# Expert tiles of 64 rows, two experts side by side in a block, with their weights copied to a fixed place first

## The chip, the cores and the metric

The kernel runs on one core of one Trainium2 chip. The metric is the device time of one execution in microseconds (us). Three runs of the kernel before took 737.65, 740.65 and 736.37 us; the median is 737.65.

A core has TensorE (matrix multiplies), VectorE, ScalarE and GpSimd (elementwise work; GpSimd also builds the indirect DMAs), and SyncE, which here issues most of the ordinary DMAs. They run independently and wait for one another by semaphores.

## The reference

One transformer layer on x of shape (4, 512, 128), float32: attention with 16 heads, then a mixture of experts, each with a residual and a layer norm. Only the second part is touched by the change.

```python
logits = flat @ router_w.T + router_bias          # flat: 2048 tokens x 128; 32 experts
scores = softmax(logits)
topk_scores, topk_idx = top_k(scores, 4)
topk_scores = topk_scores / topk_scores.sum(-1)
h = silu(einsum('nd,ehd->neh', flat, gate_w)) * einsum('nd,ehd->neh', flat, up_w)
expert_out = einsum('neh,edh->ned', h, down_w)    # hidden width 128
out = (take_along_axis(expert_out, topk_idx) * topk_scores).sum(1)
out = out + silu(flat @ sgate_w.T) * (flat @ sup_w.T) @ sdown_w.T
x = layernorm(x + out)
```

There are 2048 x 4 = 8192 pairs of a token and an expert. How many of them an expert gets depends on the data.

## The kernel before

**Attention** (to about 528 us) works through 32 slots, one per batch and pair of heads. In it the routing of batches 0 to 2 is interleaved. The change does not touch it.

**Routing and rows in DRAM.** For each token and choice, GpSimd scatters a row of 144 words (the token's 128 values, its gate, and the number of its place in the output) to the DRAM tensor `rows`, in which each expert has a region of its own (`scatter_rows`, L1361). The regions were cleared before. So each expert's tokens lie together, in a number that only the chip knows.

**Shared experts** (528 to 580 us): `shared_up`, `shared_silu`, `shared_mult`, `shared_down`. In between, VectorE and TensorE make the table of tiles: `count_tiles` rounds each expert's count up to tiles of 128 rows, `table_sum` sums them, `find_tiles` gives for each tile its expert, its first row and how many rows are real, `table_spread` and `keep_tables` put the first two as integers on one partition (`table_int`). `trash` holds for every row beyond the count a place in the output tensor that nobody reads.

**The expert loop** (580 to 707 us) runs over 96 tiles of 128 rows, taken as 48 pairs q. At most 8192/128 + 32 = 96 tiles are needed. The weights of all 32 experts lie in SBUF (`experts`, loaded from 528 us on). Per pair:

- SyncE reads the first rows from the table into registers (L345) and loads two tiles from `rows` to `x_tile` (L352), up to seven pairs ahead, limited by `e_scaled`.
- TensorE: `e_turn` transposes the tiles (L628); ScalarE evicts them (`e_take`, L832). `e_up` multiplies them with gate and up weights of the pair's two experts (L636); the weights are the moving operand and are addressed by registers, which TensorE loads every four pairs (L670). ScalarE applies silu (`e_act`, L838), VectorE multiplies (`e_mult`, L1235), `e_turn_hidden` transposes (L647), ScalarE evicts (`e_take_hidden`, L846), `e_down` multiplies with the down weights (L656).
- VectorE's `e_scale` makes the output places (`y_idx`, L1244), multiplies by the gates (L1246) into one of four buffers `y_tile`, and waits first for the DMAs that last read this buffer.
- GpSimd scatters the two tiles to `choices` (L1402), one indirect DMA each.

The loops are software pipelined, and each engine's program order is fixed. TensorE in iteration q: `e_up(q)`, `e_down(q-2)`, `e_turn(q+2)`, `e_turn_hidden(q-1)` (L668 to L682). ScalarE: `e_act(q)`, `e_take(q+2)`, `e_take_hidden(q-1)` (L849 to L855). VectorE: `e_mult(g)`, `e_scale(g-2)` (L1251 to L1255). Buffers between stages are double.

**The end** (707 to 735 us): SyncE gathers `choices` by token, the four choices are summed with the residual, and the last layer norm is applied and stored.

Of the kernel before, what the change touches and what calls it, by code (L numbers as in the profile page):

```python
# [24 lines left out]
P = 128  # L25
# [12 lines left out]
EXPERT_TILES = 96  # L38
TILE_PAIRS = EXPERT_TILES // 2
# [3 lines left out]
AHEAD = 7  # L43
SCATTERS = 3
FILLS = EXPERTS * REGION // P * ROW // FILL
ROUTE_COLS = 3 * P + 5 * EXPERTS + 4
# [10 lines left out]
def layer_program(nc, x, gamma, beta, wqk, wv, wout, bout, rope, router_w, router_b, route, places, shared_w,  # L57
                  expert_w, rows, choices, out):
    with ExitStack() as ctx:
# [62 lines left out]
        part_no = route_sb[:, SCALARS:SCALARS + 1]  # L122
        table_add = route_sb[:, SCALARS + 1:SCALARS + 4]
        trash_rows = route_sb[:, SCALARS + 4:SCALARS + 4 + P]
# [19 lines left out]
        below = sb("below", [P, 2, EXPERTS])  # L144
        table_parts = sb("table_parts", [P, 3, EXPERTS])
        table = sb("table", [P, 3])
        table_bufs = q_sin[:].rearrange("p a n -> p (a n)")
        table_diag = table_bufs[:, 0:3 * P].rearrange("p (c n) -> p c n", c=3)
        unreal = table_bufs[:, 3 * P:4 * P]
        trash = table_bufs[:, 4 * P:5 * P].bitcast(I32)  # L150
        table_int = sb("table_int", [1, 2 * P], I32)
# [9 lines left out]
        y_idx = sb("y_idx", [P, 4, 2], U32)  # L161

# [58 lines left out]
        rows_cleared = sem("rows_cleared")  # L221
        rows_filled, rows_full = sem("rows_filled"), sem("rows_full")
# [72 lines left out]
        def _(sp):  # L295
# [48 lines left out]
            for n in range(EXPERT_TILES // 8):  # L344
                _, starts = nc.values_load_multi_w_load_instructions(  # L345
                    table_int[0:1, P + 8 * n:P + 8 * n + 8], engines=[mybir.EngineType.SP], min_val=0,
                    max_val=EXPERTS * REGION - P, skip_runtime_bounds_check_because=IN_RANGE)
                for i, start in enumerate(starts, 8 * n):
                    q, a = i // 2, i % 2
                    if a == 0:  # L350
                        positive(sp, e_scaled, q - AHEAD + 1)
                    sp.dma_start(x_tile[:, q % AHEAD, a, :].bitcast(I32), rows[bass.ds(start, P), :]).then_inc(x_tile_in[q % AHEAD], 16)  # L352

            for n in range(4):
                sp.wait_ge(y_out[n], 32 * (TILE_PAIRS // 4))
# [13 lines left out]
        def _(pe):  # L369
# [227 lines left out]
            def table_spread():  # L597

                pe.wait_ge(t_spread, 1)
                nc.tensor.matmul(psum[:, MISC_1, 0:3 * P], all_ones, table_diag.rearrange("p c n -> p (c n)"),  # L600
                                 start=True, stop=True).then_inc(t_wide, 1)
# [21 lines left out]
            def e_turn(q):  # L623

                pe.wait_ge(x_tile_in[q % AHEAD], 32 * (q // AHEAD + 1))
                positive(pe, e_taken, q - 1)
                for a in range(2):
                    mm = nc.tensor.transpose(psum[:, E_TURN[q % 2], a * P:(a + 1) * P], x_tile[:, q % AHEAD, a, 0:D], ident[:])  # L628
                mm.then_inc(e_turned, 1)

            def e_up(q, e):

                pe.wait_ge(e_taken, q + 1)
                positive(pe, e_hidden, q - 1)
                for a in range(2):
                    mm = nc.tensor.matmul(psum[:, E_GATE_UP[q % 2], a * 2 * HIDDEN:(a + 1) * 2 * HIDDEN],  # L636
                                          xT_e[:, q % 2, a * P:(a + 1) * P],
                                          experts[:, bass.ds(e[a], 1), 0:2, :].rearrange("p o m n -> p (o m n)"),
                                          start=True, stop=True)
                mm.then_inc(e_gated, 1)  # L640

            def e_turn_hidden(q):

                pe.wait_ge(e_hidden, q + 1)
                positive(pe, e_hiddenT, q - 1)
                for a in range(2):
                    mm = nc.tensor.transpose(psum[:, E_HIDDEN[q % 2], a * P:(a + 1) * P],  # L647
                                             hidden_e[:, q % 2, a * P:(a + 1) * P], ident[:])
                mm.then_inc(e_hidden_turned, 1)

            def e_down(q, e):

                pe.wait_ge(e_hiddenT, q + 1)
                positive(pe, e_scaled, q - 1)
                for a in range(2):
                    mm = nc.tensor.matmul(psum[:, E_DOWN[q % 2], a * D:(a + 1) * D], hiddenT_e[:, q % 2, a * P:(a + 1) * P],  # L656
                                          experts[:, bass.ds(e[a], 1), 2, :].rearrange("p o n -> p (o n)"),
                                          start=True, stop=True)
                mm.then_inc(e_downed, 1)
# [5 lines left out]
            for n in range(4):  # L665
                pe.wait_ge(experts_in[n], 16)
            expert_of = {}
            for q in range(-2, TILE_PAIRS + 2):  # L668
                if q % 4 == 0 and q < TILE_PAIRS:
                    _, loaded = nc.values_load_multi_w_load_instructions(  # L670
                        table_int[0:1, 2 * q:2 * q + 8], engines=[mybir.EngineType.PE], min_val=0,
                        max_val=EXPERTS - 1, skip_runtime_bounds_check_because=IN_RANGE)
                    for i in range(4):
                        expert_of[q + i] = loaded[2 * i:2 * i + 2]
                if 0 <= q < TILE_PAIRS:
                    e_up(q, expert_of[q])
                if q >= 2:
                    e_down(q - 2, expert_of.pop(q - 2))
                if q + 2 < TILE_PAIRS:
                    e_turn(q + 2)  # L680
                if 1 <= q <= TILE_PAIRS:
                    e_turn_hidden(q - 1)  # L682
# [3 lines left out]
        def _(act):  # L686
# [162 lines left out]
            for q in range(-2, TILE_PAIRS + 1):  # L849
                if 0 <= q < TILE_PAIRS:  # L850
                    e_act(q)
                if q + 2 < TILE_PAIRS:
                    e_take(q + 2)
                if q >= 1:
                    e_take_hidden(q - 1)  # L855
# [8 lines left out]
        def _(dve):  # L864
# [305 lines left out]
            def count_tiles():  # L1170

                dve.wait_ge(t_turned, 1)
                chain(nc.vector.tensor_scalar(tiles_int[:], psum[0:EXPERTS, MISC_1, 0:P], float(P - 1), None, ALU.add))
                chain(nc.vector.tensor_scalar(tiles_int[:], tiles_int[:], 7, None, ALU.arith_shift_right))
                nc.vector.tensor_scalar(tiles_of_e[:], tiles_int[:], 1.0, None, ALU.max).then_inc(t_counted, 1)

            def find_tiles():

                dve.wait_ge(t_summed, 1)
                sums = psum[:, MISC_0, 0:2 * EXPERTS]  # L1180
                nc.vector.tensor_scalar(below[:].rearrange("p c e -> p (c e)"), sums, part_no, None, ALU.is_le)
                chain(nc.vector.tensor_scalar(table_parts[:, 2, :], psum[:, MISC_0, 0:EXPERTS], float(P), None, ALU.mult))
                nc.vector.tensor_tensor(table_parts[:, 1, :], region_of, table_parts[:, 2, :], ALU.subtract)
                nc.vector.tensor_copy(table_parts[:, 0, :], expert_no)
# [66 lines left out]
            for g in range(TILE_PAIRS + 2):  # L1251
                if g < TILE_PAIRS:
                    e_mult(g)
# [247 lines left out]
```

## Time and profile before

| | |
|---|---|
| median of 3 runs | 737.65 us |
| the profiled execution's own time | 736.62 us |
| its span, first to last instruction | 734.8 us |
| TensorE busy | 637.7 us (87%) |
| VectorE busy | 498.5 us (68%) |
| ScalarE busy | 385.9 us (53%) |
| GpSimd busy | 495.8 us (67%) |
| mean granted TensorE clock | 0.960 of 2.4 GHz |

"Busy" is the time in which an engine executed something. The shares are averages over stages with different limits. PE is TensorE, PEld its weight loads, DVE is VectorE, ACT ScalarE, POOL GpSimd, SP SyncE; a q behind the name is the engine's instruction queue. A float32 matmul appears as two records with a weight load each. Tiles have the names of the buffers in which they lie: `headT` is `y_tile`, `probsT` is `x_tile`, `q_sin` holds the table, `arena` the expert weights, and `qk_swap` the four buffers of the expert loop. A timeline row gives start, duration, engine, line, operation, output<-input, and in brackets the idle time before it with its releaser.

### The profile page before, as it was taken

Reading aid. Unit: us, or ns where it says so; the run is one execution under the profiler, and the core shown is the slowest. Engines: PE = TensorE matmul, PEld = TensorE weight load, DVE = VectorE, ACT = ScalarE, POOL = GpSimd, SP = SyncE. Lnnn points to the kernel's source line nnn. Section 1 sums busy time; section 2 is a strip of 40 time slices with the busy share of each in tenths; the row PEclk is TensorE's granted clock in tenths of the full one; section 3 lists DMA queues with packets and bytes.
Section 4 is the critical chain, followed back from the end, with each engine's and each line's share of the span. In section 5 each row is a group of like instructions: output and inputs, shape, how many; then the busy total and the mean of one; then the engine's idle time right before and its main releaser. Section 6 shows DMA issues by size and latency. Waiting matters only on the chain. (4 is left out here: it accounts for less than half of the span.)

```text
span 734.8 us, 13032 instructions
## 1 busy us (share of the span) xinstructions
PE 637.7 (87%) x3981; PEld 398.2 (54%) x3981; DVE 498.5 (68%) x1239; ACT 385.9 (53%) x944; POOL 495.8 (67%) x470
## 2 busy tenths in 40 slices
PE   3679999999999999999999999999989998888500
PEld 2345565555555555555655555555455686667400
DVE  6837787777787997787889777798675343333217
ACT  2536665566755656675566657565441354444303
POOL 4599677656765555798887788772726277777752
PEclk9979999999999999999999999999999999999955
DMA  6336644564444645512111121110361243333243
GB/s 225 101 122 230 204 145 151 187 216 165 144 155 159 217 163 168 191 44 64 42 42 42 49 67 42 42 42 5 116 293 50 77 132 111 111 115 108 72 171 143
DMA packets 58565, 90.41 MB, mean 123 GB/s; under 512 B 9985, under 2 KB 27521, under 8 KB 57345
## 3 DMA queue, kind: packets, MB, share of 16 engines
q1 hardware_dynamic: 32592, 39.76, 19.0%
q10 hardware_dynamic: 20784, 38.80, 14.6%
q0 software_dynamic: 5120, 11.02, 4.1%
q8 instruction: 34, 0.56, 0.3%
q14 instruction: 35, 0.28, 0.1%
HBM read 22.96 MB, written 49.81 MB: 99 GB/s over the span
## 5 line engine op out<-in xcount | busy, mean ns | idle before, releaser
L745 ACT ACTIVATE arena<-psum,neg_max 128x512 f32<-128x512 f32 x256 | 173.7, 684 | 183.4 <-DVE neg_max L948 183.4
L948 DVE TENSOR_REDUCE neg_max<-psum 128x1 f32<-128x512 f32 x256 | 164.8, 685 | 94.3 <-PE psum L395 93.4
L409 PE MATMUL psum<-ident,arena 128*128 128x128 f32 x1024 | 140.6, 281 | 2.0 <-ACT probsT L764 2.0
L424 PE MATMUL psum<-probsT,arena 128*64 128x512 f32 x512 | 138.0, 618 | 0.0
L409 PEld LDWEIGHTS psum<-ident,arena 128*128 128x128 f32 x1024 | 110.3, 141 | 50.8 <-issue 40.0
L1402 POOL DMA_INDIRECT choices<-headT,y_idx x96 | 91.9, 958 | 42.0 <-issue 28.4
L1316 POOL TENSOR_TENSOR qk_flat<-qk_flat,rope_sb 128x512 f32<-128x512 f32 x31 | 39.6, 1279 | 79.9 <-DMA qk_swap<-qk_flat 79.9
L956 DVE COPY probsT<-psum 128x512 f32<-128x512 f32 x128 | 87.0, 680 | 3.0 <-PE psum L409 2.9
L1333 POOL TENSOR_TENSOR qk_lo<-qk_flat,qk_hi 128x512 fp32r<-128x512 f32 x63 | 80.8, 1283 | 4.9
L764 ACT ACTIVATE probsT<-psum 128x512 f32<-128x512 f32 x128 | 76.1, 595 | 4.8 <-PE psum L409 4.8
L395 PE MATMUL psum<-qk_hi,qk_lo 64*128 64x512 f32 x256 | 64.2, 497 | 14.1 <-POOL qk_lo L1333 7.9
L1361 POOL DMA_INDIRECT rows<-x_rows,slot_idx x64 | 62.2, 972 | 20.1 <-issue 17.0
L974 DVE SCALAR_TENSOR_TENSOR x_tok<-psum,inv_sum,x_tok 128x128 f32<-128x128 f32 x256 | 71.4, 341 | 4.8 <-PE psum L508 4.7
L395 PEld LDWEIGHTS psum<-qk_hi,qk_lo 64*128 64x128 f32 x256 | 24.5, 186 | 83.7 <-issue 46.4
L1330 POOL TENSOR_TENSOR qk_hi<-qk_flat,ones_c 128x512 fp32r<-128x512 f32 x63 | 66.2, 1051 | 0.1
L1312 POOL TENSOR_TENSOR qk_flat<-qk_flat,qk_swap 128x512 f32<-128x512 f32 x31 | 40.0, 1291 | 26.7 <-DMA qk_swap<-q_sin 26.6
L636 PE MATMUL psum<-arena,qk_swap 128*128 x192 | 52.5, 398 | 1.7 <-ACT qk_swap L832 1.1
L395 PE MATMUL psum<-qk_lo,qk_hi 64*128 64x512 f32 x256 | 51.3, 396 | 0.0
L395 PE MATMUL psum<-qk_hi 64*128 64x512 f32 x256 | 51.2, 395 | 0.0
L745 ACT ACTIVATION_READ_ACCUMULATOR arena<-psum,neg_max 128x1 f32 x256 | 50.4, 197 | 0.0
L1244 DVE TENSOR_TENSOR y_idx<-probsT,q_sin 128x2 uint32<-128x2 int32 x48 | 7.6, 158 | 60.8 <-DMA choices<-headT,y_idx 60.8
L1319 POOL TENSOR_TENSOR qk_flat<-qk_flat,qk_swap 128x512 f32<-128x512 f32 x32 | 40.9, 1278 | 9.0 <-DMA qk_swap<-q_sin 6.6
(147 smaller groups left out, 1028.4 us busy)
## 6 DMA issues: line engine op xcount, KB each, us to landing
rows<-shared_sb ACTq DMA_DIRECT2D x36, 1024.0 KB, 6.8
qk_swap<-q_sin SPq DMA_DIRECT2D x128, 64.0 KB
qk_swap<-qk_flat SPq DMA_DIRECT2D x124, 64.0 KB
probsT<-rows SPq DMA_DIRECT2D x96, 72.0 KB, 1.9
arena<-in_expert_w SPq DMA_DIRECT2D x4, 1536.0 KB, 12.4
arena<-choices SPq DMA_DIRECT2D x4, 1024.0 KB, 7.9
choices<-headT,y_idx POOLq DMA_INDIRECT x96
wqk_raw<-in_wqk SPq DMA_DIRECT2D x8, 128.0 KB, 4.2
```

Source lines behind the costliest of these rows:

```text
L395: mm = nc.tensor.matmul(psum[:, (2 * c + a) % SCORE_BANKS, :], left[HALF_ROWS[a]], right[HALF_ROWS[a]], start=(n == 0), stop=(n == 2))
L409: mm = nc.tensor.transpose(psum[:, (TURN_A, TURN_B)[a], i * P:(i + 1) * P], probs[:, 2 * (p % 2) + a, i, j * P:(j + 1) * P], ident[:])
L424: mm = nc.tensor.matmul(psum[HALF_ROWS[a], MIX, :], v_sb[:, j, pair // TILES, col:col + HEAD_DIM], probsT[:, n % 2, a, :], start=(j == 0), ...
L745: nc.scalar.activation(probs[:, 2 * (s % 2) + a, j, :], psum[:, u % SCORE_BANKS, :], ACT.Exp, bias=neg_max[:, s % 2, a, j:j + 1], accum_ou ...
L764: nc.scalar.activation(probsT[:, n % 2, 0, :], psum[:, TURN_A, :], ACT.Copy).then_inc(probsT_a_done, 1)
L948: nc.vector.tensor_reduce(neg_max[:, s % 2, a, j:j + 1], psum[:, u % SCORE_BANKS, :], AX_X, ALU.max, negate=True).then_inc(maxed, 1)
L956: nc.vector.tensor_copy(probsT[:, n % 2, 1, :], psum[:, TURN_B, :]).then_inc(probsT_b_done, 1)
L974: ins = nc.vector.scalar_tensor_tensor(x_tok[:, n, :], psum[:, (MISC_0, MISC_1)[a], i * P:(i + 1) * P], inv_sum[:, p % 2, a, i:i + 1], x_t ...
L1330: nc.gpsimd.tensor_tensor(high, flat, ones_c[:, 0:1].broadcast_to([P, SEQ]), ALU.mult)\
L1333: nc.gpsimd.tensor_tensor(qk_lo[:, p % 2, m, :], flat, high.bitcast(F32), ALU.subtract)\
L1361: nc.gpsimd.indirect_dma_start(out=rows, out_offset=bass.IndirectOffsetOnAxis(ap=slot_idx[:, b % 2, i, k:k + 1], axis=0), in_=x_rows[:, i, ...
L1402: nc.gpsimd.indirect_dma_start(out=choices, out_offset=bass.IndirectOffsetOnAxis(ap=y_idx[:, q % 4, a:a + 1], axis=0), in_=y_tile[:, q % 4 ...
```

## The change

Tiles have 64 rows. The most that can be needed is 8192/64 + 32 = 160, which are put in twos into 80 blocks of 128 rows, and these in twos into 40 groups. A block's halves can belong to different experts: rows 0 to 63 to one, 64 to 127 to the other.

- SyncE issues four loads of 64 rows per group. GpSimd scatters two blocks of 128 rows per group as before, so 80 indirect DMAs instead of 96.
- The transposes, silu, product, scale and evictions work on two blocks of 128, as before on two tiles.
- `e_up` and `e_down` become four matmuls each: a stationary operand of 64 columns, output on one half of PSUM's partitions.
- Their weights no longer come from `experts` by register. For each group, ScalarE copies the three matrices of each block's first expert and VectorE those of the second to `staged[g % 4]`, two copies of 128x384 float32 each. Both engines read the expert numbers into registers, eight per two groups. TensorE reads no registers any more, and waits in `e_up` for both engines' copies.
- ScalarE copies two groups ahead (`stage_first(g+2)` at the end of iteration g), VectorE one (`stage_second(g+1)` at the end of iteration g).
- The table is made for two halves per block, with more and smaller operations on VectorE and three matmuls in `table_spread` instead of one. The pad of `choices` shrinks.

```diff
-EXPERT_TILES = 96
-TILE_PAIRS = EXPERT_TILES // 2
+HALF_TILE = P // 2
+BLOCKS = (TOP_K * BATCH * SEQ // HALF_TILE + EXPERTS) // 2
+GROUPS = BLOCKS // 2
...
+        staged = [buf[:, 0:4 * 3 * HIDDEN].rearrange("p (q a m n) -> p q a m n", q=2, a=2, m=3)
+                  for buf in (rope_sb[:].rearrange("p a b n -> p (a b n)"), x_rows[:].rearrange("p i k n -> p (i k n)"),
+                              xT[:].rearrange("p b n -> p (b n)"), normed_tok[:].rearrange("p n d -> p (n d)"))]
...
-                    q, a = i // 2, i % 2
-                    if a == 0:
-                        positive(sp, e_scaled, q - AHEAD + 1)
-                    sp.dma_start(x_tile[:, q % AHEAD, a, :].bitcast(I32), rows[bass.ds(start, P), :]).then_inc(x_tile_in[q % AHEAD], 16)
+                    g, blk, a = i // 4, i // 2 % 2, i % 2
+                    if i % 4 == 0:
+                        positive(sp, e_scaled, g - AHEAD + 1)
+                    sp.dma_start(x_tile[HALF_ROWS[a], g % AHEAD, blk, :].bitcast(I32),
+                                 rows[bass.ds(start, HALF_TILE), :]).then_inc(x_tile_in[g % AHEAD], 16)
...
+            def e_up(g):
+
+                pe.wait_ge(e_taken, g + 1)
+                pe.wait_ge(first_staged, g + 1)
+                pe.wait_ge(second_staged, g + 1)
+                positive(pe, e_hidden, g - 1)
+                for blk in range(2):
+                    for a in range(2):
+                        at = blk * P + a * HALF_TILE
+                        mm = nc.tensor.matmul(psum[HALF_ROWS[a], E_GATE_UP[g % 2], blk * 2 * HIDDEN:(blk + 1) * 2 * HIDDEN],
+                                              xT_e[:, g % 2, at:at + HALF_TILE],
+                                              staged[g % 4][:, blk, a, 0:2, :].rearrange("p m n -> p (m n)"),
+                                              start=True, stop=True)
                 mm.then_inc(e_gated, 1)
...
+                for blk in range(2):
+                    for a in range(2):
+                        at = blk * P + a * HALF_TILE
+                        mm = nc.tensor.matmul(psum[HALF_ROWS[a], E_DOWN[g % 2], blk * D:(blk + 1) * D],
+                                              hiddenT_e[:, g % 2, at:at + HALF_TILE],
+                                              staged[g % 4][:, blk, a, 2, :], start=True, stop=True)
                 mm.then_inc(e_downed, 1)
...
-            for q in range(-2, TILE_PAIRS + 2):
-                if q % 4 == 0 and q < TILE_PAIRS:
-                    _, loaded = nc.values_load_multi_w_load_instructions(
-                        table_int[0:1, 2 * q:2 * q + 8], engines=[mybir.EngineType.PE], min_val=0,
-                        max_val=EXPERTS - 1, skip_runtime_bounds_check_because=IN_RANGE)
...
+            for g in range(-2, GROUPS + 2):
+                if 0 <= g < GROUPS:
+                    e_up(g)
+                if g >= 2:
+                    e_down(g - 2)
+                if g + 2 < GROUPS:
+                    e_turn(g + 2)
+                if 1 <= g <= GROUPS:
+                    e_turn_hidden(g - 1)
...
+            def stage_first(g, e):
+
+                positive(act, e_downed, g - 3)
...
+                for blk in range(2):
+                    ins = nc.scalar.activation(staged[g % 4][:, blk, 0, :, :].rearrange("p m n -> p (m n)"),
+                                               experts[:, bass.ds(e[2 * blk], 1), :, :].rearrange("p o m n -> p (o m n)"),
+                                               ACT.Copy)
+                ins.then_inc(first_staged, 1)
...
+            for g in range(-2, GROUPS + 1):
+                if 0 <= g < GROUPS:
+                    e_act(g)
+                if g + 2 < GROUPS:
+                    e_take(g + 2)
+                if g >= 1:
+                    e_take_hidden(g - 1)
+                if g + 2 < GROUPS:
+                    if g % 2 == 0:
+                        _, loaded = nc.values_load_multi_w_load_instructions(
...
+                    stage_first(g + 2, expert_of.pop(g + 2))
...
+                for a in range(2):
+                    nc.vector.tensor_scalar(below[:, 0, a, :], started, half_no[:, a:a + 1], None, ALU.is_le)
+                    nc.vector.tensor_scalar(below[:, 1, a, :], ended, half_no[:, a:a + 1], None, ALU.is_le)
...
+                for a in range(2):
+                    ins = nc.vector.tensor_tensor(table_parts[:, :, a, :], choice[:],
+                                                  below[:, 0, a:a + 1, :].broadcast_to([P, 3, EXPERTS]), ALU.mult)
...
                 for c in range(3):
-                    ins = nc.vector.tensor_scalar(table_diag[:, c, :], ident[:], table[:, c:c + 1], None, ALU.mult)
+                    for a in range(2):
+                        ins = nc.vector.tensor_scalar(table_diag[:, c, a, :], ident[:, 0:BLOCKS], table[:, c, a:a + 1], None,
+                                                      ALU.mult)
...
+            def stage_second(g, e):
+
+                positive(dve, e_downed, g - 3)
...
+                for blk in range(2):
+                    ins = nc.vector.tensor_copy(staged[g % 4][:, blk, 1, :, :].rearrange("p m n -> p (m n)"),
+                                                experts[:, bass.ds(e[2 * blk + 1], 1), :, :].rearrange("p o m n -> p (o m n)"))
+                ins.then_inc(second_staged, 1)
...
-            for g in range(TILE_PAIRS + 2):
-                if g < TILE_PAIRS:
+            for g in range(-1, GROUPS + 2):
+                if 0 <= g < GROUPS:
                     e_mult(g)
                 if g >= 2:
                     e_scale(g - 2)
+                if g + 1 < GROUPS:
+                    if g % 2 == 1:
+                        _, loaded = nc.values_load_multi_w_load_instructions(
...
+                    stage_second(g + 1, expert_of.pop(g + 1))
...
-            for q in range(TILE_PAIRS):
+            for q in range(GROUPS):
                 pool.wait_ge(e_scaled, q + 1)
```

## Rows read from the trace of the kernel before

**Rows 1.** Chain of waits, summed by line: share of the span

```profile
by line: POOL choices L1402 12.0%; issue 4.4%; PE psum L536 1.7%; PE psum L524 1.3%; PE psum L521 1.2%; DMA choices<-headT,y_idx 0.7%; DMA arena<-choices 0.7%; DVE x_tok L890 0.7%; DVE stats L867 0.6%; PE psum L636 0.4%; DVE x_tok L893 0.4%
```

**Rows 2.** Groups of instructions, 560 to 734.8 us: busy, mean ns | idle, releasers

```profile
L1402 POOL DMA_INDIRECT choices<-headT,y_idx x96 | 91.9, 958 | 42.0 <-issue 28.4 <-DVE headT L1246 13.6
```

**Rows 3.** Line L1402: min/median/max ns, first and last start us

```profile
L1402 POOL DMA_INDIRECT choices<-headT,y_idx x96: 954/958/967, 586.4 to 706.3; - x96
```

**Rows 4.** Timeline, 589 to 592 us: start us, us, engine, line, operation

```profile
589.37 0.73 PEld L636 LDWEIGHTS psum<-arena,qk_swap 128*128 128x128 f32 x4
...
590.55 0.38 ACT L838 ACTIVATE qk_swap<-psum 128x256 f32<-128x256 f32 x1 [0.42 <-PE psum L636]
...
590.96 0.42 DVE L1235 TENSOR_TENSOR qk_swap<-psum,qk_swap 128x256 f32<-128x256 f32 x1 [0.92 <-ACT qk_swap L838]
...
591.14 0.73 PEld L636 LDWEIGHTS psum<-arena,qk_swap 128*128 128x128 f32 x4
...
591.31 0.15 DVE L1244 TENSOR_TENSOR y_idx<-probsT,q_sin 128x2 uint32<-128x2 int32 x1
591.37 0.42 DVE L1246 TENSOR_TENSOR headT<-psum,probsT 128x256 f32<-128x256 f32 x1
```

**Rows 5.** Timeline of VectorE near 543 us

```profile
543.35 0.23 DVE L1033 TENSOR_SCALAR picked<-marked 128x128 f32<-128x128 f32 x1
```

**Rows 6.** Groups of VectorE over the span

```profile
L937 DVE CAST qk_hi<-qk_flat 128x512 fp32r<-128x512 f32 x1 | 0.4, 428 | 0.0
```

**Rows 7.** Timeline near 643 us

```profile
642.96 0.42 DVE L1246 TENSOR_TENSOR headT<-psum,probsT 128x256 f32<-128x256 f32 x1
...
643.62 0.58 PEld L656 LDWEIGHTS psum<-arena,qk_swap 128*128 128x128 f32 x4 [0.39 <-issue]
```

**Rows 8.** Line L670 on TensorE's queue

```profile
L670 PEldq TENSOR_LOAD <-table_int x12: 588/592/805, 580.3 to 679.5; - x12
```

**Rows 9.** Timeline, 526 to 528 us

```profile
526.47 0.23 PEld L424 LDWEIGHTS psum<-probsT,arena 128*64 128x64 f32 x4 [0.74 <-ACT probsT L764]
...
527.62 0.60 ACT L736 ACTIVATE headT<-psum 128x512 f32<-128x512 f32 x1 [1.81 <-PE psum L424]
```

**Rows 10.** Timeline of TensorE, 300 to 303.5 us

```profile
300.83 1.09 PE L409 MATMUL psum<-ident,arena 128*128 128x128 f32 x8
301.85 1.08 PE L424 MATMUL psum<-probsT,arena 128*64 128x512 f32 x4
302.86 0.50 PE L395 MATMUL psum<-qk_hi,qk_lo 64*128 64x512 f32 x2
```

**Rows 11.** Stretch of TensorE: length, busy (instructions), granted clock, DMA share, GB/s

```profile
628.00:652.00 24.00, 21.09 (x117) 0.87 0.39 115
```

**Rows 12.** Line L636, 640 to 660 us: min/median/max ns

```profile
L636 PE MATMUL psum<-arena,qk_swap x32: 379/379/635, 640.0 to 658.0; 128*128 x32
```

**Rows 13.** Line L352 on SyncE's queue

```profile
L352 SPq DMA_DIRECT2D probsT<-rows x96: 332/333/1192, 575.7 to 682.3; - x96
```

**Rows 14.** Timeline, 329 to 332 us

```profile
329.41 1.15 POOL L1361 DMA_INDIRECT rows<-x_rows,slot_idx  x1 [0.92 <-issue]
...
329.67 1.11 DVE L879 TENSOR_SCALAR normed_tok<-x_tok,mean_var,std 128x128 f32<-128x128 f32 x4
```

**Rows 15.** Timeline near 453 us

```profile
452.86 2.26 DVE L879 TENSOR_SCALAR normed_tok<-x_tok,mean_var,std 128x128 f32<-128x128 f32 x4
```

**Rows 16.** Timeline, 556 to 582 us

```profile
560.67 0.68 DVE L1192 TENSOR_SCALAR q_sin<-ident,table 128x128 f32<-128x128 f32 x3
...
561.27 0.68 DVE L1160 TENSOR_TENSOR qk_flat<-psum,qk_flat 128x512 f32<-128x512 f32 x1
...
562.05 0.19 PEld L536 LDWEIGHTS psum<-shared_sb,qk_flat 128*128 128x128 f32 x1 [0.24 <-DVE qk_flat L1160]
...
580.76 0.66 ACT L832 ACTIVATE qk_swap<-psum 128x256 f32<-128x256 f32 x2 [4.64 <-PE psum L628]
581.27 0.73 PEld L636 LDWEIGHTS psum<-arena,qk_swap 128*128 128x128 f32 x4 [0.57 <-issue]
```

More of the change, by code:

```diff
@@ L621, in _ @@
                     table_spread()
[L623 to L628, printed above, removed]
-                mm.then_inc(e_turned, 1)
[L631 to L639, printed above, removed]
-                mm.then_inc(e_gated, 1)
@@ L642, in e_turn_hidden, with e_turn @@
[L642 to L648, printed above, removed]
-                mm.then_inc(e_hidden_turned, 1)
[L651 to L658, printed above, removed]
+            def e_turn(g):
+                pe.wait_ge(x_tile_in[g % AHEAD], 64 * (g // AHEAD + 1))
+                positive(pe, e_taken, g - 1)
+                for blk in range(2):
+                    mm = nc.tensor.transpose(psum[:, E_TURN[g % 2], blk * P:(blk + 1) * P], x_tile[:, g % AHEAD, blk, 0:D],
+                                             ident[:])
+                mm.then_inc(e_turned, 1)
@@ new lines, in e_turn_hidden, with e_down @@
+            def e_turn_hidden(g):
+                pe.wait_ge(e_hidden, g + 1)
+                positive(pe, e_hiddenT, g - 1)
+                for blk in range(2):
+                    mm = nc.tensor.transpose(psum[:, E_HIDDEN[g % 2], blk * P:(blk + 1) * P],
+                                             hidden_e[:, g % 2, blk * P:(blk + 1) * P], ident[:])
+                mm.then_inc(e_hidden_turned, 1)
+            def e_down(g):
+                pe.wait_ge(e_hiddenT, g + 1)
+                positive(pe, e_scaled, g - 1)
+                for blk in range(2):
[4 more added lines that the diff above has]
+                                              staged[g % 4][:, blk, a, 2, :], start=True, stop=True)
@@ L1172, in count_tiles @@
                 dve.wait_ge(t_turned, 1)
[L1173 to L1174 removed]
+                chain(nc.vector.tensor_scalar(tiles_int[:], psum[0:EXPERTS, MISC_1, 0:P], float(HALF_TILE - 1), None, ALU.add))
+                chain(nc.vector.tensor_scalar(tiles_int[:], tiles_int[:], 6, None, ALU.arith_shift_right))
                 nc.vector.tensor_scalar(tiles_of_e[:], tiles_int[:], 1.0, None, ALU.max).then_inc(t_counted, 1)
@@ L1185, in find_tiles @@
-                chain(nc.vector.tensor_tensor(below[:, 0, :], below[:, 0, :], below[:, 1, :], ALU.subtract))
-                chain(nc.vector.tensor_tensor(table_parts[:, 2, :], table_parts[:, 2, :], counted[:], ALU.add))
-                chain(nc.vector.tensor_tensor(table_parts[:], table_parts[:],
-                                              below[:, 0:1, :].broadcast_to([P, 3, EXPERTS]), ALU.mult))
+                started, ended = psum[:, MISC_0, 0:EXPERTS], psum[:, MISC_0, EXPERTS:2 * EXPERTS]
@@ L1437, in route_constants @@
     at += 3 * EXPERTS
-    k[:, at] = p
-    k[:, at + 2] = P * p
-    k[:, at + 3] = -P * p
-    k[:, at + 4:] = TRASH + p[:, None] + P * p[None, :]
+    for a in range(2):
+        half = 2 * p + a
+        k[:, at + a] = half
+        k[:, at + 4 + a] = HALF_TILE * half
+        k[:, at + 6 + a] = -HALF_TILE * half
+    k[:, at + 8] = p % HALF_TILE
+    k[:, at + 9:] = TRASH + p[:, None] + P * np.arange(BLOCKS)[None, :]
     return k
```

111 lines of the change are left out of this document (66 added, 45 removed).

## The prediction

> **What bounds the kernel now.** I began with the chain of waits, since the busy shares mix an attention stage with an expert stage. In its summary GpSimd's issue line L1402 is the largest term of the end of the program and nearly nothing else of the expert stage is on it [rows 1]. The groups of instructions from 560 us on tell why: L1402 issues 96 scatters, each 958 ns busy with about 0.30 us of issue between, 91.9 + 42.0 us [rows 2] (13.6 of the idle are waits for the scale, nearly all before the first). They start from 586.4 to 706.3 [rows 3], so 119.9 / 95 = 1.262 us a step. A pair of tiles costs GpSimd 2.53 us.
>
> TensorE is not the bound there. Where nothing holds it back, the weight load of one e_up starts at 589.37 and that of the next at 591.14, 1.77 us for a pair [rows 4]. GpSimd is late by 0.76 us per pair, and the others wait in turn.
>
> So a reader of the views alone would say: 80 scatters instead of 96 save 16 x 1.262 = 20.2 us. What decides is whether something else now takes longer than 2.53 us for a group.
>
> **The change part by part.** The removed tiles: 48 pairs become 40 groups. If GpSimd stayed the bound, this would be the whole gain.
>
> *The order on VectorE.* This is the step I take as decisive. stage_second(g+1) stands behind e_mult(g) and e_scale(g-2) in VectorE's program, and e_up(g+1) now waits for it. e_mult(g) itself waits for silu(g), and that for e_up(g). Before, e_up(q+1) waited only for e_mult(q-1), and so two pairs were in flight on TensorE; now up, silu, product, scale, two copies and the next up follow one another in a ring, one turn per group. Queued behind the new waits on TensorE are e_down, e_turn and e_turn_hidden, and behind them ScalarE's evictions. The ring, priced by starts in the stretch where TensorE ran freely:
> - first weight load of e_up to start of silu: 589.37 to 590.55, 1.18 us [rows 4]
> - silu to product: 590.55 to 590.96, 0.41 [rows 4]
> - product to scale, with y_idx between: 590.96 to 591.37, 0.41 [rows 4]
> - scale to the first copy: 0.35, as from the product to what followed it at 591.31, an operation of the same 256 columns [rows 4]
> - two copies of 128x384 from SBUF to SBUF. The nearest rows are a single-input operation of 128 columns at 0.23 us [rows 5] and one of 512 columns at 428 ns [rows 6]; on the line between them 384 columns cost 0.36 us. A successor starts some 0.08 us before the end of its forerunner (0.42 against 0.35 above), so 0.28 + 0.36 = 0.64. The other bound is one column per cycle, as the PSUM operations: the product's 0.42 for 256 columns is 0.15 + 0.27, so 384 would cost 0.55, and the two 1.03. I take the first, because its rows have SBUF operands as the copy has
> - end of the last copy to TensorE's weight load: 642.96 + 0.42 to 643.62, 0.24 [rows 7]
> - the table load: TENSOR_LOAD takes 0.59 us on TensorE's queue [rows 8]. On VectorE it stands between scale and copy in every second group. It starts with the scale and hides 0.35 of itself; with some 0.1 for the registers it costs 0.34 in every second group, 0.17 each (bounds 0 and 0.35)
> - granted clock and the half arrays: 0.10, below.
>
> Sum 1.18 + 0.41 + 0.41 + 0.35 + 0.64 + 0.24 + 0.17 + 0.10 = 3.50 us for a group against 2.53 for a pair. With the good end of all terms it is 3.2, with slow copies 3.9.
>
> *Half-array matmuls.* e_up becomes four matmuls onto 64 rows of PSUM each. mix (L424) is that form already: two halves with 512 moving columns, the same columns in total as a full e_up pair. From its weight load to the ScalarE copy that reads it, 526.47 to 527.62, are 1.15 us [rows 9], against 1.18 for the full form, so the halves ran side by side and I add nothing but 0.03. If they did not, the e_up would need its 1.03 us of array time twice, less 0.18 of overhead: 0.85 more. The Trainium skill, page "TensorEngine Tiling (Array Packing)", section Tiling Modes, says that a change of tiling mode drains the engine, and the new loop changes it twice in a group. Here eight transposes start at 300.83, mix at 301.85 and the 64-row scores at 302.86 [rows 10]: 1.02 for eight transposes and 1.01 for mix leave no visible drain. By the row the sum stays; by a drain of the size of the 0.24 us release above it would be 0.5 us more each group.
>
> *TensorE's clock.* From 628 to 652 the granted clock is 0.87, with TensorE busy 21.09 of 24 us [rows 11]; a record of e_up takes 379 ns at the median and 635 at most between 640 and 660 [rows 12]. With the ring TensorE works 1.8 to 2.0 of 3.5 us. At 0.93 the 0.85 us of array time cost 0.07, which is in the sum; at 1.2 GHz throughout they cost 0.85.
>
> *ScalarE's copies* stand two groups ahead, beside the ring. Its group is three evictions of 0.38 [rows 4], two copies of 0.57 (1.5 times 0.38) and at most one table load of 0.59: 2.9 us, under 3.5. If the ring were gone this would be the next bound after, or before, GpSimd.
>
> *SyncE's loads* are now four of 64 rows instead of two of 128. An issue takes 333 ns [rows 13], with registers about 0.42; four and half a table load are 2.0 us. Covered at 3.5 as at 2.53, and seven groups are ahead. GpSimd's scatters, 2.53 us a group, now wait in their turn.
>
> *Copies against scatters.* A copy from SBUF to SBUF may meet a scatter's issue. The one clear meeting: VectorE's L879 x4 took 1.11 us beside the scatter at 329.41, and that scatter took 1.15 instead of 0.96 [rows 14]; beside a GpSimd tensor operation the same four took 2.26 [rows 15]. So the price falls on GpSimd, 0.19 us, and there it is covered. The Trainium skill, page "SBUF — State Buffer", section Who interferes with whom, says that such an operation and GpSimd exclude each other and that whoever starts second waits in full. The tensor operation agrees; in the scatter's case VectorE started second and did not wait. By the rule it would wait up to 0.96 us: a rival below.
>
> *The start.* Table making on VectorE gets four compares for one, two products for one, and six spreads of 80 columns for three of 128 (three take 0.68 [rows 16]): about 1.0 us more. shared_mult follows without idle at 561.27, and TensorE's weight load at 562.05 waits for it [rows 16], so this lands on the path, and all that follows moves by 1.0. Then ScalarE, whose first eviction is at 580.76, must load the table and copy twice before e_up(0), which started at 581.27 [rows 16]: 580.76 + 1.0 + 0.30 + 0.69 + 1.04 + 0.13 = 583.9, 2.7 later than before.
>
> *The total.* Two turns without a scale, 3.09 each, then 37 of 3.50: e_up(39) at 583.95 + 6.18 + 129.5 = 719.6. Its tail (silu start 1.18, product 0.41 and its own 0.42, release 0.24, transposes 0.50, eviction 0.51, e_down 0.75 as far as the scale, scale 0.48, release 0.24, the second scatter 1.26; estimates from the same kinds of rows) is 6.0. The last scatter starts at 725.6 instead of 706.3 [rows 3], 19.3 us later; what follows (landing, gather, last norm, 28.5 us) is untouched. On the profiled execution's 736.62 us (span 734.8 and 1.8 around it) that gives 755.9; the median of the runs shown is 1.0 higher, so 757.
>
> **The rivals.**
> 1. GpSimd stays the bound, and the kernel gets faster: 80 x 1.262 = 101.0 us, saving 20.2, less the 2.7 and about 2 of ring before the first scatter: 722. It holds if a turn takes under 2.53 us. The idle of L1402 speaks for it, the program order against it: I find no term of the ring that could go. Break-even is a turn of 3.0 (39 x 0.5 = 19.5 takes all of the loss), 0.2 below my best bounds. Chance 0.06, and 0.05 for something between, within 0.5%.
> 2. The copies run at one column per cycle: turn 3.9, 39 x 0.39 = 15 more, 772. Chance 0.10.
> 3. Halves one after the other, or the clock down at 1.2 GHz: turn 4.35, 33 more, 790. Mix and a granted clock that is never below 0.87 in the loop before speak against it, the new idle of TensorE for it. Chance 0.11.
> 4. A copy waits behind a scatter's issue. GpSimd starts its scatter as soon as the scale is done, so the second copy, or in table groups the first, can meet it: 0.3 to 0.96 a turn, 769 to 794. The scatter at 329.41 speaks against it [rows 14]. It is what the Trainium skill's rule above would do here. Chance 0.08.
>
> **How the numbers follow.** The ring at 3.2 to 3.8 has 0.60, which is 745 to 769. Below 745 lie rival 1 and its neighbour, above 769 rivals 2 to 4. Range 742 to 784. About 0.5% (3.7 us) is what can be told from no change. Faster 0.06, same 0.05, slower 0.89.
>
> **What would show it.** In the profile after: e_up weight loads 3.5 us apart and released by VectorE's staging copy; TensorE waiting some 1.5 us a group for it; GpSimd's L1402 line idle about a third of the time and released by the scale; no wait of y_idx for the scatters' landings any more; copies of 0.36 us on VectorE; the granted clock above 0.9. The prediction is wrong if GpSimd's scatters still follow at 1.26 us, or if the last wait before e_up is not for VectorE's copy.

## The result, and the profile after

The changed kernel takes 752.84 us (median of 4 runs, 752.19 to 754.1) where the kernel before, run beside it, takes 738.27 us (4 runs). The ratio is 1.020, with a 95% interval of 1.018 to 1.0226: 14.6 us slower. The prediction was 757 us. The profiled execution took 752.96 us with a span of 751.2.

GpSimd's line of scatters, L1475 (L1402 before, [rows 3]), tells in four lines that the bound has moved. The view is one line's instructions; after the durations come the first and the last start.

```profile
L1475 POOL DMA_INDIRECT choices<-headT,y_idx x80: 954/960/1142, 596.4 to 722.8; - x80
its engine sat idle before it (us, times) until:
  DVE headT L1293: 54.9, 39
  issue: 12.5, 41
```

There are 80 scatters instead of 96, as meant, yet they stretch over 126.4 us where the 96 took 119.9. Before, the wait for the scale was 13.6 us in all, almost only ahead of the first scatter [rows 2]. Now nearly every group waits for it, 39 times; 20.0 of the 54.9 us stand ahead of the first scatter, and the other 38 waits have 34.9 us, 0.92 each.

The timeline of one turn says what the scale itself was waiting for (columns as in [rows 4]).

```profile
641.27 0.38 ACT L843 ACTIVATE qk_swap<-psum 128x256 f32<-128x256 f32 x1 [0.42 <-PE psum L641]
641.29 0.42 DVE L1293 TENSOR_TENSOR headT<-psum,probsT 128x256 f32<-128x256 f32 x1
...
641.63 0.62 DVE L1307 COPY x_rows<-arena 128x384 f32 x2
641.98 1.09 POOL L1475 DMA_INDIRECT choices<-headT,y_idx  x1 [1.07 <-DVE headT L1293]
...
642.47 0.66 PEld L654 LDWEIGHTS psum<-x_rows,qk_swap 128*64 128x64 f32 x8 [1.25 <-ACT qk_swap L843]
642.50 1.08 PE L654 MATMUL psum<-x_rows,qk_swap 128*64 128x256 f32 x8 [1.04 <-ACT qk_swap L843]
...
643.38 0.64 PE L676 MATMUL psum<-normed_tok,qk_swap 128*64 128x128 f32 x8
643.62 0.38 ACT L849 ACTIVATE qk_swap<-psum 128x256 f32<-128x256 f32 x1 [0.51 <-PE psum L654]
643.95 0.20 PEld L641 LDWEIGHTS psum<-ident,probsT 128*128 128x128 f32 x2 [0.17 <-issue]
...
644.03 0.42 DVE L1282 TENSOR_TENSOR qk_swap<-psum,qk_swap 128x256 f32<-128x256 f32 x1 [1.79 <-issue]
644.44 0.42 DVE L1293 TENSOR_TENSOR headT<-psum,probsT 128x256 f32<-128x256 f32 x1
...
644.94 0.63 DVE L1307 COPY xT<-arena 128x384 f32 x2
...
645.14 0.99 POOL L1475 DMA_INDIRECT choices<-headT,y_idx  x1 [0.80 <-DVE headT L1293]
...
645.83 0.44 PE L654 MATMUL psum<-xT,qk_swap 128*64 128x256 f32 x2 [1.22 <-DVE xT L1307]
```

Read it as a circle: VectorE's two copies (L1307) end at 642.25, e_up's weight load starts at 642.47, silu (L849) at 643.62, the product (L1282) at 644.03, the scale (L1293) at 644.44, the next copies at 644.94, and only then the next e_up. The first lines put ScalarE behind the weight load of 642.47, but its eviction (L843) had ended at 641.65; the wait that ended last was for the copies, as the last line names it. From one copy to the next 3.31 us pass here. Over the loop the matmuls of e_up start at 586.10 for the first group and at 713.86 for the last: 127.8 / 39 = 3.28 us a group. The first two turns are longer than the rest, for a reason of their own that is taken up further below.

The waits of 590 to 715 us (us in total, times, longest) show it from TensorE's side. The four L1307 lines are the four buffers of the staged weights.

```profile
POOL choices L1475 <- DVE headT L1293: 53.8, 37, 20.0
PEld psum L654 <- ACT qk_swap L843: 43.9, 33, 1.4
...
PE psum L654 <- DVE xT L1307: 12.3, 10, 1.6
...
PE psum L654 <- DVE rope_sb L1307: 10.8, 9, 1.2
PE psum L654 <- DVE normed_tok L1307: 9.8, 9, 1.3
...
PE psum L654 <- DVE x_rows L1307: 6.7, 7, 1.1
```

And two stretches (columns as in [rows 11], with the busy times of PE, PEld, DVE, ACT and POOL). In the second no engine is busy for more than two thirds of the time, and the granted clock is full. In the first, which holds the first two turns, TensorE has the lower of its two clock levels, 0.50.

```profile
586.00:592.50 6.50, 5.53 (x22) 2.70 (x22) 1.38 (x4) 3.46 (x10) 0.00 (x0) 0.50 0.27 54
640.00:660.00 20.00, 13.19 (x130) 9.82 (x128) 8.45 (x30) 11.60 (x31) 12.54 (x13) 1.00 0.33 89
```

### The profile page after: what moved, and what is told of

Its sections match the earlier page's. It is cut to its first block and busy times, and to the rows that moved or that the text cites. A ratio compares the mean times of both kernels' runs of the same rounds, so it can differ in the third digit from the quotient of the medians.

```text
span 751.2 us, 13758 instructions
## 1 busy us (share of the span) xinstructions
PE 631.1 (84%) x4209; PEld 382.2 (51%) x4209; DVE 519.2 (69%) x1303; ACT 413.0 (55%) x1000; POOL 484.9 (65%) x454
## 5 line engine op out<-in xcount | busy, mean ns | idle before, releaser
L1475 POOL DMA_INDIRECT choices<-headT,y_idx x80 | 80.0, 1000 | 67.4 <-DVE headT L1293 54.9
L1389 POOL TENSOR_TENSOR qk_flat<-qk_flat,rope_sb 128x512 f32<-128x512 f32 x31 | 39.6, 1278 | 84.5 <-DMA qk_swap<-qk_flat 84.5
L1282 DVE TENSOR_TENSOR qk_swap<-psum,qk_swap 128x256 f32<-128x256 f32 x40 | 17.0, 425 | 74.9 <-ACT qk_swap L849 60.6
L517 PEld LDWEIGHTS psum<-wout_sb,headT 64*128 64x128 f32 x512 | 31.1, 188 | 25.9 <-issue 25.9
```

Of the source, the lines that this page charges most:

```text
L1475: nc.gpsimd.indirect_dma_start(out=choices, out_offset=bass.IndirectOffsetOnAxis(ap=y_idx[:, q % 4, a:a + 1], axis=0), in_=y_tile[:, q % 4 ...
```

## The experiments

Two theories stood against each other after the result. *Ring*: the place of the copies in VectorE's order is what costs. *Sum of work*: the additional work itself, smaller matmuls or more copies, costs, wherever it stands. The edits are against the changed kernel unless the text says otherwise. The first four ran beside 17 runs of the kernel before (737.68 us), the others beside 13 (736.57 us).

**One copy more in the ring.** VectorE makes a third copy of 128x384 per group, to a place that nobody reads.

```diff
+                ins = nc.vector.tensor_copy(spare[g % 4],
+                                            experts[:, bass.ds(e[3], 1), :, :].rearrange("p o m n -> p (o m n)"))
                 ins.then_inc(second_staged, 1)
```

> VectorE makes a third copy of 128x384 per group, to a place that nobody reads, at the same point of its program. Theory (ring): each group costs one more copy start to start, 0.28 us, so 39 x 0.28 = 11 us more than the changed kernel, 764 us. Rival (something off VectorE sets the pace): within 2 us of the changed kernel's 753.

Measured: 764.03 us, ratio 1.0372 (1.0328 to 1.0415), 11.2 us more than the changed kernel. The last scatter starts at 733.8 instead of 722.8. A third copy should be 0.28 us more a turn, as a copy starts about 0.28 after the one before it (two take 0.62 to 0.63, one takes 0.35), and 39 x 0.28 = 11. That the sum fits to the tenth is partly luck. The scatters of this profile start earlier, at 594.5, and stretch over 139.3 us instead of 126.4, 0.33 more for each of 39 turns. Near 640 us a turn without a table load (VectorE reading expert numbers into its registers) takes 3.41 instead of 3.15, which is the copy; one with it takes 3.73 instead of 3.32, 0.14 more than the copy, and the runs do not show why. What VectorE does behind the scale is on the path at its full length at least.

**The copies two groups ahead.**

```diff
-                if g + 1 < GROUPS:
+                if g + 2 < GROUPS:
...
-                    stage_second(g + 1, expert_of.pop(g + 1))
+                    stage_second(g + 2, expert_of.pop(g + 2))
```

> VectorE copies two groups ahead, as ScalarE does, so its copies leave the ring up, silu, product, scale, copy, up. Theory (the ring sets the pace of the changed kernel, 3.28 us a group): the pace falls to the next bound, GpSimd's two scatters (2.53 to 2.6 us) or SyncE's four loads (four issues of 468 ns and their registers, about 2.6 to 2.8 us); 39 x 0.5 to 0.7 us less, so 726 to 735 us. Rival (ScalarE's own copies or the half-array matmuls set the pace): no change, 751 to 755 us.

**Both edits together.**

> The third copy in the kernel that copies two groups ahead. Theory (ring): the copies are off the path there, so the time is that of the two-ahead kernel within 1.5 us. Rival (VectorE's work in itself is the limit, wherever it stands): 11 us more than the two-ahead kernel.

**The copies one group ahead still, but before the product.**

```diff
             for g in range(-1, GROUPS + 2):
-                if 0 <= g < GROUPS:
-                    e_mult(g)
-                if g >= 2:
-                    e_scale(g - 2)
                 if g + 1 < GROUPS:
...
                     stage_second(g + 1, expert_of.pop(g + 1))
+                if 0 <= g < GROUPS:
+                    e_mult(g)
+                if g >= 2:
+                    e_scale(g - 2)
```

> VectorE still copies one group ahead, but ahead of the product and scale of the same iteration instead of behind them. The ring is opened in the same way, the copies then lie beside e_up and silu. Theory (ring, that is the order of VectorE's program): the same time as two groups ahead, 726 to 735 us, within 3 us of it. Rival (what counts is the distance of the copies, one group against two): near the changed kernel, 750 us or more.

Measured: 742.46 us for two ahead (ratio 1.0062, 1.003 to 1.0093), 741.11 with the third copy on top (1.005, 1.0032 to 1.0068), 741.14 with the copies before the product (1.0058, 1.0034 to 1.0081). Moving the same copies gives back 10.4 to 11.7 us, and the third copy, which cost 11.2 us in the ring, now costs nothing that can be measured. So the ring was the bound of the changed kernel, and it was the order and not the work. But the opened ring should have ended near GpSimd's pace, at 726 to 735 us, and it did not: that part of both expectations missed. The scatters of "two ahead" run from 594.4 to 712.2 (of "before the product", 593.5 to 711.5): 117.8 / 79 = 1.49 us each instead of 1.26. Its waits between 590 and 695 us name another:

```profile
PEld psum L641 <- DMA probsT<-rows: 36.1, 32, 2.4
...
PE psum L641 <- DMA probsT<-rows: 27.6, 29, 2.2
```

The copies are gone from this list. TensorE's transposes (L641) wait for the tiles to arrive. Either SyncE, which issues the loads, is now too slow, or the tiles' places come free late because ScalarE (three evictions, two copies, a table load) holds the loop up. SyncE's own line (its queue; min/median/max ns, first and last start) in the same kernel:

```profile
L360 SPq DMA_DIRECT2D probsT<-rows x160: 468/468/1417, 578.1 to 697.3; - x160
```

(697.3 - 578.1) / 159 = 0.75 us per load, 3.00 per group, against 2.98 for two scatters. SyncE goes at the pace of the loop; whether it sets that pace the next runs decide. A load of 64 rows is 468 ns of issue where the load of 128 rows was 333 [rows 13].

**VectorE makes all four copies, ScalarE none** (and two groups ahead). This takes from ScalarE the two copies of each group (0.94 us) and a table load in every second group, and leaves SyncE alone.

```diff
-                pe.wait_ge(first_staged, g + 1)
...
+                for n in range(4):
+                    ins = nc.vector.tensor_copy(staged[g % 4][:, n // 2, n % 2, :, :].rearrange("p m n -> p (m n)"),
+                                                experts[:, bass.ds(e[n], 1), :, :].rearrange("p o m n -> p (o m n)"))
```

> Two groups ahead, and VectorE makes all four copies of a group; ScalarE makes none. It is the control for the next two. Theory (with the ring open, SyncE's four loads set the pace, 4 x 0.65 us and half a table load of 0.54, 2.9 us a group): the same as two groups ahead, 739 to 744 us, since SyncE's program is unchanged. Rival (ScalarE's and TensorE's share set the pace of the two-ahead kernel): 3 us or more faster. Second rival (four copies on VectorE, about 1.2 us together, disturb GpSimd's scatters or fill VectorE): 3 us or more slower.

Measured: 740.23 us, ratio 1.0045 (1.0022 to 1.0067), as "two ahead". SyncE's loads again run from 578.2 to 697.4. ScalarE was not the holder.

**The same, and ScalarE issues one of the four loads of each group** (from group 2 on, four groups ahead).

```diff
+                    if g >= 2 and (blk, a) == (1, 1):
+                        continue
                     sp.dma_start(x_tile[HALF_ROWS[a], g % AHEAD, blk, :].bitcast(I32),
...
+                    act.dma_start(x_tile[HALF_ROWS[1], (g + 4) % AHEAD, 1, :].bitcast(I32),
+                                  rows[bass.ds(start_of.pop(g + 4), HALF_TILE), :]).then_inc(x_tile_in[(g + 4) % AHEAD], 16)
```

> As e5, but from group 2 on ScalarE issues one of a group's four loads and SyncE three. Theory (SyncE's issue sets the pace): SyncE needs 3 x 0.65 + 0.27 = 2.2 us a group, so the pace goes to GpSimd's two scatters, 2.55 to 2.7 us; 39 x 0.3 to 0.45 less, 725 to 731 us. Rival (the loads are late for another reason than SyncE's issue, such as their landing or the DMA engines): no change against e5.

**The same with two of the four loads.**

> As e6, but ScalarE issues two of the four loads. Theory (SyncE's issue set the pace, and with one load moved GpSimd sets it): SyncE needs 1.6 us, ScalarE about 1.1 + 0.3 + 1.3 = 2.7 us, so no more is gained and some may be lost: e6 plus 0 to 6 us. Rival (SyncE still sets the pace in e6): faster than e6 by more than 2 us.

Measured: 725.07 us with one load moved, ratio 0.984 (0.9798 to 0.9882), and 725.47 with two, 0.9831 (0.9782 to 0.9879). Moving one DMA issue per group gives 15.2 us, and a second one nothing more. The loads and their bytes are the same ones, so what held the loop was not their amount but their way through SyncE's queue, where the issuing alone accounts for 2.9 of the 2.98 us a group (worked out in the next section). The line of scatters, and below it the longest waits of 590 to 695 us, in the first of them:

```profile
L1477 POOL DMA_INDIRECT choices<-headT,y_idx x80: 954/958/1150, 592.3 to 692.8; - x80
its engine sat idle before it (us, times) until:
  issue: 23.2, 76
  DVE headT L1295: 19.6, 4
who waited for it (us, times):
  DVE y_idx L1293: 8.0, 9
```

```profile
PEld psum L643 <- DMA probsT<-rows: 13.6, 21, 2.0
...
PE psum L643 <- DMA probsT<-rows: 8.8, 12, 1.8
DVE y_idx L1293 <- DMA choices<-headT,y_idx: 8.0, 9, 2.0
```

The scatters follow at (692.8 - 592.3) / 79 = 1.27 us, only 4 of 80 waited for a scale, and VectorE waits for the scatters' landings again. That is the state of the kernel before, GpSimd as the bound, with 16 scatters fewer: the last starts 13.5 us earlier than before [rows 3]. This version beats both kernels. Against the changed kernel it has 27.8 us less: the order of the copies brought 10 to 12, the shared issue of the loads 15, and up to 1.7 is a difference between the groups of runs (738.27 against 736.57 for the kernel before).

**The staging without the small tiles.** The kernel before, with its 48 pairs of 128-row tiles, its two loads per pair and its full-width matmuls, but with the weights copied to a fixed place as in the change: one copy of 128x384 per pair on each of ScalarE and VectorE, VectorE's behind e_scale.

```diff
+                if g + 1 < TILE_PAIRS:
...
+                    stage_second(g + 1, expert_of.pop(g + 1))
```

> The kernel before, with its 48 pairs of 128-row tiles, but the weights copied to a fixed place: ScalarE copies the first tile's expert two pairs ahead, VectorE the second's one pair ahead and behind product and scale, as in the changed kernel. Theory (the ring costs, whatever the tiles): the ring has one copy instead of two and a table load in every fourth pair, 3.28 - 0.28 - 0.04 = 2.95 us a pair against GpSimd's 2.53, 48 x 0.42 = 20 us more than before, 754 to 762 us. Rival (the price of the change lies in the 64-row tiles, their loads and half-array matmuls): 735 to 741 us, as before.

Measured: three executions of 763.1 to 765.7 us, ratio 1.0375 (1.0332 to 1.0418). A fourth took 3374.64 us; the ratio is without it, and nothing shows its cause. Its e_up starts at 583.7 for the first pair and 723.3 for the last, 139.6 / 47 = 2.97 us a pair. So the staging by itself makes a ring that is slower than GpSimd's 2.53, even with one copy in it, and costs about 28 us over 48 turns. With the small tiles the turn is 0.31 longer, which is the second copy and the more frequent table load, and there are 8 turns fewer, and that is why the change lost less than its staging alone. The turn came as expected (2.95), the total did not: the median of the three, 764.49, is 2.5 us above the upper end of what was expected. The tail accounts for 3.0: from the last e_up to the last scatter (732.3) it has 9.0 us, as the changed kernel has, and not the 6 of my working. Its matmuls serve as a control for the half arrays; these are its lines of the timeline.

```profile
640.43 0.73 PEld L642 LDWEIGHTS psum<-normed_tok,qk_swap 128*128 128x128 f32 x4 [1.16 <-ACT qk_swap L829]
640.46 1.10 PE L642 MATMUL psum<-normed_tok,qk_swap 128*128 128x256 f32 x4 [0.95 <-DVE normed_tok L1281]
...
641.40 0.61 PE L662 MATMUL psum<-x_rows,qk_swap 128*128 128x128 f32 x4
...
641.60 0.38 ACT L835 ACTIVATE qk_swap<-psum 128x256 f32<-128x256 f32 x1 [0.85 <-PE psum L642]
641.73 0.25 PEld L632 LDWEIGHTS psum<-ident,probsT 128*128 128x128 f32 x2
```

## Why the prediction was right, and where its steps missed

Of the signs that the prediction named, these are there: e_up is released by VectorE's copies, GpSimd is idle 7.5 of 20 us and released by the scale, y_idx waits for no landing of a scatter, a copy takes 0.35 us. Two are off in size: the weight loads are 3.28 us apart on average and not 3.5, and TensorE's waits for the copies are 1.1 us (39.6 us in 35 waits) and not 1.5. One holds only in part: the granted clock is 1.00 from 593 us on, but 0.50 in the first two turns.

The likeliest case came: the ring through VectorE's copies is the bound, GpSimd waits in it, and the kernel is slower. The last scatter was forecast for 725.6 and starts at 722.8. Behind this difference of -2.8 us stand three that partly cancel (-7.9, +2.1, +3.0), so that the total came so near is partly luck.

**The turns of the ring: -7.9 us over 39.** Forecast were two of 3.09 and 37 of 3.50. Measured, by the weight loads of e_up, are two of 3.53 and 4.11 (586.07, 589.60, 593.71) and then 37 in 120.1 us, 3.25 each (the last starts at 713.83). So the 37 were 9.4 us too long in the forecast and the two 1.5 us too short. The 37 by terms, measured at 641 to 645 us in the timeline above:

| term | forecast | measured |
|---|---|---|
| weight load of e_up to silu | 1.18 | 1.15 |
| silu to product | 0.41 | 0.41 |
| product to scale | 0.41 | 0.41 |
| scale to copy, table load included | 0.35 + 0.17 | 0.34 without, 0.50 with the load |
| two copies | 0.64 | 0.62 |
| copies' end to weight load | 0.24 | 0.22 |
| clock and half arrays | 0.10 | none from the third turn on |

A turn is thus 3.15 or 3.31, alternately. Two terms were mis-sized. The table load costs 0.16 in every second group, 0.08 a turn and not 0.17: more of it than I counted lies under the scale. And the 0.10 for clock and halves was not there, since the granted clock was 1.00. The copy, priced from single-input operations with SBUF operands instead of at one column per cycle, came out at 0.35 against 0.36.

The first two turns are the opposite case. The clock that the forecast had as one small term for all turns was at its lower level here:

```profile
586.07 0.32 PEld L654 LDWEIGHTS psum<-rope_sb,qk_swap 128*64 128x64 f32 x4 [0.44 <-issue]
...
588.11 0.38 ACT L849 ACTIVATE qk_swap<-psum 128x256 f32<-128x256 f32 x1 [0.98 <-PE psum L654]
...
589.60 0.32 PEld L654 LDWEIGHTS psum<-x_rows,qk_swap 128*64 128x64 f32 x4 [0.73 <-issue]
...
591.64 0.38 ACT L849 ACTIVATE qk_swap<-psum 128x256 f32<-128x256 f32 x1 [0.70 <-PE psum L654]
```

From weight load to silu are 2.04 us, twice, where the later turns have 1.15: 0.89 a turn, 1.8 us in all. TensorE had been busy 0.5 us of the 2.5 us from 583.0 to 585.5, in part waiting for the tiles of the second group (the line of 583.37 below); then the granted clock fell from 1.00 to 0.50 and stayed there to about 592.5. The kernel before has 1.00 through its start, from 575 to 605 us. All other versions here with copied weights have 0.50 to 0.53 from 585 to 590 us, so this comes with the change and is not chance of one execution.

**The start: +2.1 us.** e_up(0) starts at 586.07 and not at 583.95. The chain of waits of the profiled execution shows the end of attention late already; the first line is of the kernel after,

```profile
534.87 1.14 DVE x_tok L1012 x4
...
580.11 0.47 SPq L360
...
582.72 0.47 SPq L360
583.37 2.02 DMA probsT<-rows
585.43 0.46 PE psum L641 x2
586.10 1.99 PE psum L654 x8
```

and the same operation stands at 531.85 in the kernel before, at 532.05 in the version with one load moved and at 532.21 in the one with a third copy. The change does not touch what lies ahead of it, and the profiled executions of all experiments lie in between, so I count these 3.0 us as a difference of executions; their cause is open. Without them the last scatter would start at about 719.8, 5.8 us ahead of the forecast, so they too brought the profile nearer to the forecast by luck. The change's own part is 586.07 - 581.27 - 3.0 = 1.8 us where I had 2.7. The step was wrong in kind too: I had ScalarE's copies as the last thing e_up(0) waits for, but it was the second group's load, whose transposes (585.43 above) come ahead of e_up(0) in TensorE's order. That was a first sign of SyncE's longer issue.

**The tail: +3.0 us.** This term I mis-sized most: 6.0 forecast, 9.0 measured. I followed the last group alone. Without an e_up the last two scales come 1.3 and 1.5 us after the one before, faster than GpSimd can scatter two blocks (2.53), and it falls behind:

```profile
716.50 0.96 POOL L1475 DMA_INDIRECT choices<-headT,y_idx  x1 [0.80 <-DVE headT L1293]
...
718.57 0.42 DVE L1293 TENSOR_TENSOR headT<-psum,probsT 128x256 f32<-128x256 f32 x1
719.02 0.95 POOL L1475 DMA_INDIRECT choices<-headT,y_idx  x1 [0.30 <-DVE headT L1293]
...
722.80 0.96 POOL L1475 DMA_INDIRECT choices<-headT,y_idx  x1 [0.30 <-issue]
```

From 716.50 on six scatters follow at 1.26 us. The last scale starts 4.74 us after the last e_up's weight load (my terms gave 4.0), and 4.2 us pass from it to the last scatter (2.0 in my terms).

**SyncE, the step that failed without showing in the total.** I wrote "four and half a table load are 2.0 us. Covered". It took the issue of a 128-row load for that of a 64-row load. With 0.65 us from load to load (582.72 - 580.11 in the chain above is four steps; 0.47 of each is issue) four loads and half of SyncE's table load of 0.53 are 2.9 us, and 2.98 is what the opened ring ran at. At 3.25 this was still hidden, so the predicted time was not hurt; but the next bounds that I named, ScalarE and GpSimd, leave out the one that decides. Whoever had moved the copies on the strength of that paragraph would have expected GpSimd's pace of 2.53 and got 2.98; the version with the copies two groups ahead took 742.46 us, and only with a load moved as well 725.07.

**The rivals.** GpSimd as the bound: refuted by its 39 waits; it came true only with both the order and SyncE's load changed. Slow copies: refuted by 0.35 us. Halves one after the other: eight half matmuls of e_up take 1.08 us where four full ones in the staging experiment take 1.10, and e_down 0.64 against 0.61, so they run side by side. The clock at 1.2 GHz: refuted for the loop as a whole, which has 1.00 from 593 us on, but true of its first two turns, where it cost the 1.8 us above.

On the drain at a change of tiling mode, that the Trainium skill, page "TensorEngine Tiling (Array Packing)", section Tiling Modes, has: from e_up's weight load to that of the transposes (L641, another mode) are 643.95 - 642.47 = 1.48 us, and 641.73 - 640.43 = 1.30 in the control without a change of mode. At most 0.18 us can be a drain, and it stands behind e_up and e_down, not between the copy and silu: 1.15 us there against 1.17 in the control.

Copies against scatters: the scatter of 641.98 starts in the middle of the two copies and takes 1.09 instead of 0.96 us, and they take their 0.62 either way. At 645.14 a scatter starts during the first copy of 644.94, so the second copy (from 645.22) starts beside a running scatter; the two take 0.63, and the scatter 0.99. No copy on VectorE in the loop took over 0.361 us, and no scatter over 1.142. The rival in which the copy waits out the scatter is refuted. By the Trainium skill, page "SBUF — State Buffer", section Who interferes with whom, whichever of the two starts second would have waited for the other in full. For a copy that starts beside a scatter's issue the measurement decides against that: only the scatter pays, 0.13 us at 641.98 and 0.18 at most (1.142 against 0.96).

## What to carry to other kernels

When a copy is put in front of a consumer, look at where it stands in the program order of the engine that makes it: behind an operation that itself waits for the consumer's last result, it closes a ring, and then every fraction of it counts at full length, while the same copy one step ahead cost nothing here that could be measured. And when tiles are cut smaller, count the instructions of every engine that issues per tile, the DMA queues first: halving the rows of a load did not halve its issue but made it longer, and doubled their number. Before calling an engine covered, work out the next bound behind the one you expect; two of them, 3.25 and 2.98 us, stood here within 0.3 us of each other.

## What was not expected of the hardware

- A load of 64 rows of 576 bytes is 468 ns of issue on SyncE and 491 to 494 on ScalarE's queue; the load of 128 such rows is 333 ns, in the kernel before and in the staging experiment alike.
- The granted clock of the changed kernel is 1.00 from 593 us on, with TensorE busy 12.9 to 13.2 of each 20 us between 600 and 700 us and idle for about 1.1 us a turn, and 1.00 again at 16.9 to 18.1 of 20 us in the version of 725.07 us. In the kernel before it was 0.87 at 21.09 of 24 us [rows 11]. What sets it these runs do not show.
- The same clock fell to 0.50 for the 6.5 us from 586 us on, after 2.5 us in which TensorE was busy for 0.5 us, and e_up's weight load to silu took 2.04 us instead of 1.15.
